# Reordering the drain of a linear-attention stage ahead of a routed feed-forward stage

### Which function is being tuned?

```python
h = layernorm(x) * (1 + ca) + sa                 # sa..gb: six rows a batch, from silu(c) @ wmod
# linear attention, 16 heads of width 8, causal prefix sums over the tokens
q, k = relu(q * gate) ** 2 + eps, relu(k * gate) ** 2 + eps
num  = einsum('bhd,bhdm->bhm', q_t, cumsum(k_t v_t))
den  = einsum('bhd,bhd->bh', q_t, cumsum(k_t)) + eps
x = x + ga * ((num / den) @ W_proj + b_proj)
h = layernorm(x) * (1 + cb) + sb
scores = einsum('btd,ed->bte', h, gate_w)        # 8 experts
p = softmax(top_2(scores))
x = x + gb * sum_e p_e * ((silu(h @ w1_e) * (h @ w2_e)) @ w3_e)
```

### Which lines change?

The weight units leave the drain of the last batches. They are put behind the last rows of h: four units, then the counts of the second group, then eight units; they take turns in four PSUM banks instead of two. The head sums of the last batch are called ahead of the scores of batch B-3, and its projection ahead of the transposes of batch B-2. The groups of the routing become 5 and 3 batches instead of 6 and 2, and its last part (links 10 to 25) is cut into three pieces, so that the routing comes in five; copies of scores, and the exponentials of ACT, stand between them in a new order.

```diff
-    GROUPS = ((0, 6 * NT), (6 * NT, 8 * NT))
+    GROUPS = ((0, 5 * NT), (5 * NT, 8 * NT))
...
-        unit_bank = [m_bank if u < 4 or u % 2 else x_bank for u in range(UNITS)]
+        unit_bank = [bank[4 + u % 4] for u in range(UNITS)]
...
             h2_of(B - 3)
-            take_unit(0)
-            take_unit(1)
+            scale_of_x2(B - 2)
             row_of_h2(B - 3)
-            take_unit(2)
-            scale_of_x2(B - 2)
-            take_unit(3)
             h2_of(B - 2)
-            take_unit(4)
+            scale_of_x2(B - 1)
             row_of_h2(B - 2)
-            scale_of_x2(B - 1)
-            take_unit(5)
-            take_unit(6)
+            exp_of_difference(0)
             h2_of(B - 1)
-            take_unit(7)
             row_of_h2(B - 1)
-            exp_of_difference(0)
-            for u in range(8, UNITS):
+            for u in range(4):
                 take_unit(u)
             exp_of_difference(1)
+            for u in range(4, UNITS):
+                take_unit(u)
...
             stats_of_x2(B - 2)
             mean_of_x2(B - 2)
-            copy_scores(B - 3)
-            dve.wait_ge(s["more_ready"], 5)
             route(0, 0, 6)
             divide(B - 1)
             route(0, 6, 10)
             add_x(B - 1)
             stats_of_x2(B - 1)
             mean_of_x2(B - 1)
+            copy_scores(B - 3)
+            route(0, 10, 13)
             copy_scores(B - 2)
-            route(0, 10, LINKS)
+            route(0, 13, 19)
+            route(0, 19, LINKS)
             copy_scores(B - 1)
             route(1, 0, 6)
             route(1, 6, 10)
-            route(1, 10, LINKS)
+            route(1, 10, 13)
+            route(1, 13, 19)
+            route(1, 19, LINKS)
...
                 if u == 0:
                     pe.wait_ge(s["w_in"], 16 * 2 * E)
+                    wait(pe, "score_done", B)
+                    wait(pe, "h2row_done", B)
+                    wait(pe, "x2_done", B)
                     wait(pe, "lnden_done", B)
-                if unit_bank[u] is x_bank:
-                    wait(pe, "x2_done", B)
-                wait(pe, "unit_done", u if u < 5 else u - 1)
+                wait(pe, "unit_done", u - 3)
...
             rows_of_h2(B - 4)
             x2_transposes(B - 3)
-            prepare(0)
+            head_sums(B - 1, 1)
             scores(B - 3)
-            prepare(1)
             rows_of_h2(B - 3)
-            prepare(2)
-            head_sums(B - 1, 1)
-            prepare(3)
+            project(B - 1)
             x2_transposes(B - 2)
-            project(B - 1)
             scores(B - 2)
-            prepare(4)
             rows_of_h2(B - 2)
-            prepare(5)
-            prepare(6)
             x2_transposes(B - 1)
-            prepare(7)
             scores(B - 1)
             rows_of_h2(B - 1)
-            for u in range(8, UNITS):
+            count_pairs(0)
+            for u in range(4):
                 prepare(u)
-            count_pairs(0)
             count_pairs(1)
+            for u in range(4, UNITS):
+                prepare(u)
```

More of the change, by code:

```diff
@@ L1012, in route @@
                     dve.tensor_reduce(other, ra, AX.X, ALU.min).then_inc(s["route"], 1)
-                if to == LINKS:
+                if first <= 10 < to:
                     mine(10)
@@ L1021, in route @@
                                       two_.unsqueeze(2).to_broadcast(four), ALU.add).then_inc(s["route"], 1)
+                if first <= 13 < to:
                     mine(13)
                     pairs_of(pair[:, :, t0:t1].rearrange("p c n -> p n c"), both28[:, t0:t1, :], "route")
+                if to == LINKS:
                     wait(dve, "ratio_done", n + 1)
```

### Where does the old version spend its time?

One profiled execution on the slowest core, in us unless ns is written; L12 is line 12 of the kernel. 1 busy time (PEld: TensorE's weight loads), 2 busy tenths in 40 slices (PEclk: granted clock), 3 DMA queues, 4 the chain that ended last, 5 costly groups with the idle time before them and its releaser, 6 DMA issues.

```text
span 387.6 us, 6865 instructions
## 1 busy us (share of the span) xinstructions
PE 324.3 (84%) x1902; PEld 222.0 (57%) x1902; DVE 268.6 (69%) x704; ACT 235.2 (61%) x427; POOL 220.5 (57%) x219
## 2 busy tenths in 40 slices
PE   0997699997999898777985808699999999999970
PEld 0752132332333333314454607599999999999970
DVE  2643699996988798887344698156566877777671
ACT  1547878885879576531333310287888888888840
POOL 3102499999999999989433021777403742333331
PEclk9999899998999899987568755599999999999995
DMA  4892941000010101101002200456401310000000
GB/s 132 228 258 5 78 105 32 27 3 28 0 29 17 37 3 55 42 14 54 27 0 84 37 3 0 118 160 165 123 3 29 92 42 30 30 23 27 24 29 14
DMA packets 28882, 21.36 MB, mean 55 GB/s; under 512 B 7063, under 2 KB 25902, under 8 KB 28846
## 3 DMA queue, kind: packets, MB, share of 16 engines
q1 hardware_dynamic: 25728, 12.39, 14.4%
q0 software_dynamic: 3072, 8.52, 7.8%
q10 hardware_dynamic: 46, 0.01, 0.0%
HBM read 14.50 MB, written 8.52 MB: 59 GB/s over the span
## 4 chain that ended last, share of the span: by engine, by line
PE 24%; issue 13%; POOL 10%; DVE 8%; DMA 1%; ACT 1%; POOLq 0%; DVEq 0%; ACTq 0%
PE psum L1514 11%; POOL out_dram L451 6%; POOL xn L397 2%; PE psum L1525 2%; PE psum L1526 2%; PE psum L1373 2%; DVE in_slot L1150 2%; POOL qkv_j L382 1%; PE psum L1400 1%; DVE kvsum L904 1%; PE psum L1332 1%; PE psum L1340 1%; DMA blk<-token_rows,token_of 1%; PE psum L1495 1%; PE psum L1384 1%
## 5 line engine op out<-in xcount | busy, mean ns | idle before, releaser
L1514 PE MATMUL psum<-x_all,w_now 128*128 x728 | 98.2, 279 | 0.8 <-DVE x_all L1174 0.8
L1514 PEld LDWEIGHTS psum<-x_all,w_now 128*128 128x128 f32 x728 | 90.5, 195 | 1.2 <-issue 1.1
L904 DVE TENSOR_TENSOR_SCAN kvsum<-rho,psum 128x512 f32<-128x512 f32 x64 | 76.2, 1207 | 16.4 <-POOL qkv_j L382 13.4
L382 POOL TENSOR_TENSOR qkv_j<-kvsum,qk_k 128x512 f32<-128x512 f32 x64 | 84.3, 1339 | 2.5 <-DVE kvsum L904 1.3
L728 ACT ACTIVATE w_now<-w_both 128x768 f32 x91 | 76.0, 836 | 12.0 <-DVE table L1160 11.9
L451 POOL DMA_INDIRECT out_dram<-blk,token_of x32 | 31.1, 973 | 65.9 <-DVE blk L1184 65.0
L1207 DVE TENSOR_TENSOR hid<-act_h,psum 128x256 f32<-128x256 f32 x91 | 38.1, 419 | 25.8 <-ACT act_h L750 24.9
L750 ACT ACTIVATE act_h<-psum 128x256 f32<-128x256 f32 x91 | 34.9, 383 | 27.6 <-PE psum L1514 27.5
L1323 PE MATMUL psum<-vT,selv 32*128 32x512 f32 x128 | 37.0, 653 | 7.4 <-DVE kvsum L904 5.1
L440 POOL DMA_INDIRECT blk<-token_rows,token_of x32 | 30.9, 966 | 18.8 <-issue 9.4
L1168 DVE SCALAR_TENSOR_TENSOR blk<-psum,blk 128x128 f32 x91 | 28.5, 313 | 15.4 <-issue 11.2
(11 more groups left out here) (219 smaller groups left out, 579.2 us busy)
## 6 DMA issues: line engine op xcount, KB each, us to landing
w_nat<-in_L_ffn_w_dram SPq DMA_DIRECT2D x8, 256.0 KB, 4.2
token_rows<-gb_rows SPq DMA_DIRECT2D x8, 256.0 KB, 12.3
token_rows<-x_all SPq DMA_DIRECT2D x8, 256.0 KB, 2.4
token_rows<-h_row SPq DMA_DIRECT2D x8, 256.0 KB, 3.4
w_nat<-in_L_ffn_w_dram SPq DMA_DIRECT2D x8, 128.0 KB, 4.6
x_all<-in_L_attn_x_dram SPq DMA_DIRECT2D x1, 512.0 KB, 3.9
blk<-token_rows,token_of POOLq DMA_INDIRECT x32, 3.2
out_dram<-blk,token_of POOLq DMA_INDIRECT x32, 2.2
```

The lines of the kernel that those rows point to most:

```text
L382: pool.tensor_tensor(qkv_j[j][:, :], kvsum[g % NK][:, :], qk_k[n % 2][:, :], ALU.mult)\
L904: dve.tensor_tensor_scan(kvsum[g % NK][:, :], rho[n % 2][:, :], rep_bank(n, j), 0.0, ALU.mult, ALU.add).then_inc(s["kvsum_done"], 1)
L1514: last = pe.matmul(bank[i % 3][:, c_ * 128:(c_ + 1) * 128], w_now[i % NW][:, c_ * 128:(c_ + 1) * 128], x_flat[:, bass.ds(xs[i], 128)], sta ...
```

### How long did it take before?

| what | before |
|---|---|
| median time | 387.19 us |
| time of the profiled execution | 389.43 us |
| span of its trace | 387.6 us |
| granted clock of PE, mean of the span | 0.899 |
| busy PE, DVE, ACT, POOL | 324.3, 268.6, 235.2, 220.5 us |
| last prefix scan of the attention ends | 186.33 us |
| transposes of one weight unit on PE, at 191.55 us and at 204.17 us | 1.06 us, 0.63 us |
| copy of one weight unit by ACT | 0.60 us |
| residual of the last batch, its statistics, its means | 0.69, 0.87, 0.38 us |
| first gather of token rows issued | 243.10 us |
| first matmul of the visits | 247.84 us |

### What did the forecast say?

No engine full; a chain of waits bounds the drain up to the scan over the counts. Moving that scan from 222.73 to 218.3 us gains 4.4 us, kept to the end: 382.8 us predicted, range 380.6 to 385.3 us.

### Faster or slower?

The edit saved 2.5% of the run time.

The changed kernel takes 376.99 us, the median of 4 runs (376.59 to 382.34), against 387.16 us for the kernel before; a fifth run took 378.79 us. The ratio is 0.9745 (interval 0.9713 to 0.9777). A second set of 4 runs gave 379.04 us (376.6 to 381.69) against 388.84 us, ratio 0.9756 (0.9639 to 0.9874).

A forecast was written before the change was run, and what follows sets the result against it.

The forecast's parts named there:

- The last layer norm: On POOL in the drain: start at 202.2 us instead of 206.44, a gain of 4.2 us.
- an earlier scan over the counts: End of the drain: scan starts near 218.3 us instead of 222.73, 4.4 us gained, what follows unchanged.
- The head sums were put at 191.8 us: Last batch on PE: called early, the sums run from about 191.8 to 193.7 us instead of being reached at 197.19.
- The new wait that it named: Transposes of B-2 need the copy of the scores of B-3, which now comes behind the means; no size given.
- the way from the end of the head sums to the end of the projection: On PE: scores and rows of h of B-3, then the projection, from 193.7 us to near 197.7 us.
- four units took 1.91 us, not 2.5 us: On PE ahead of the second counts: four weight units take about 2.5 us, and those counts start near 216 us.
- the second exponential: On ACT behind the four unit copies, ahead of the scan over the counts: near 217 us.
- The low clock that it feared for counts and units: PE stays at the low clock after gaps: counts and units take about 11.4 us instead of 7, time 388.2 us.
- the head sums behind three units: On PE before the change: products ready at 188.63 us, sums reached only at 197.19 us behind three weight units.
- the row that it quoted for the layer norm: Profile rows cited for the last layer norm's start at 202.2 us instead of 206.44, 4.2 us gained.

The follow-up runs named there:

- order on TensorE and ScalarE together: Kernel before with head sums and projection called earlier on TensorE and both scales ahead of the weight copies on ScalarE; 384.91 us, ratio 0.9952.
- the kernel with one line of ScalarE moved: Kernel before with the scale of the layer norm of B-2 put ahead of the first weight copy on ScalarE; 383.18 us, ratio 0.9953.

### Why the direction was right and the size was not

**The main cause.** The drain of the attention became 7.3 us shorter (36.40 to 29.09 us from the last prefix scan to the scan over the counts; 28.98 us in a second trace), with everything behind it as long as before. TensorE's mean granted clock in the drain was 0.71 before and 0.70 after, so a higher clock is not the reason. It was a chain of short steps on four engines, many of them issued late because of their place in an engine's queue. TensorE was busy for 13.85 of the first 14 us of the drain before, but three weight units, which nothing in this chain needs, were among its work, and ScalarE's small instructions stood behind the copies of these units. The last layer norm on POOL started 20.11 us behind the prefix scan and now starts at 13.96 us, which is 6.15 of the 7.3 us. The way from the last scores to the scan fell from 8.91 to 7.79 us.

**Several moves share it.** Two waits met at the projection of the last batch. One ran from ScalarE's scale of the layer norm of B-2 over POOL to the transposes that stood ahead of the projection. The other ran from the head sums, which stood behind three weight units, over the division. Adding the parts one after the other to the kernel before gives drains of 36.40 us before, 33.98 us with the weight units alone moved, 31.18 us with the two scales early as well, 29.79 us with the routing split in 5 and 3 batches on top, and 29.09 us with head sums and projection early too, which is the whole change. The steps are 2.4, 2.8, 1.4 and 0.7 us. Only the middle three traces are alike in granted clock at the start of the drain (about 0.7 in the first 2 us and 1.00 in the next 2); the first and the last stood at 0.50 for the first 6 us, so 2.8 us for the scales and 1.4 us for the routing are shown, and 2.4 and 0.7 us hold a change of the clock as well. The shortest run of each of these kernels (383.99, 383.99, 381.12, 380.07 and 376.59 us) gives steps of 0, 2.9, 1.1 and 3.5 us, which agrees for the middle two and not for the others. Taken out of the whole change instead, the late scales alone lengthen the drain to 31.99 us, although the clock was higher in its first 8 us. The early scale of B-2 alone, put into the kernel before, already gave a drain of 29.56 us, but with the clock at 1.00 where it had been 0.50: there the wait and the clock are not told apart.

**The parts need each other.** With the old split of 6 and 2 batches, the early head sums ended at 190.46 us and the division came 3.7 us later, since DVE first had to copy and rank the scores of B-3. With 5 and 3 batches it follows within 0.1 us. Likewise, with the routing of before, order on TensorE and ScalarE together gave a drain of 29.82 us and the early scale alone 29.56 us, at nearly the same granted clock: the early sums brought nothing while the division was blocked.

**Where the prediction was right.** It expected a faster kernel through an earlier scan over the counts, a gain that everything behind the scan keeps; it came (164.87 and 164.89 us from the scan to the end). The head sums were put at 191.8 us and started at 191.97 us. The new wait that it named is there: the transposes of B-2 waited 2.34 us for the copy of the scores of B-3. In the changed kernel the chain does run as forecast, from the head sums over scores, rows of h and projection to the residual and the means, with no gap above 0.1 us from 192.04 to 198.39 us.

**Where it failed: the lengths of the steps.** It had the scan over the counts at 218.3 us; the trace has 215.71 us, a gain of 7.0 us and not 4.4 us. The term of its sum that was most wrong is the way from the end of the head sums to the end of the projection: it charged 4.0 us (193.7 to 197.7 us), and measured are 2.4 us (193.91 to 196.28 us). It did not say how the 4.0 us are made up; the durations of the trace before give them, 1.88 us for the scores and 1.06 us for the rows of h, both at a granted clock of 0.50, and 1.06 us for the projection. After the change the clock was 0.51 during the head sums and 1.00 from their end to the end of the projection, and scores took 1.06 us and rows of h 0.63 us. The last layer norm therefore started at 200.58 us and not at 202.2 us, which is 1.6 of the missing 2.6 us. The other 1.0 us is behind the scores: four units took 1.91 us, not 2.5 us, and the second exponential came at 214.24 us, not near 217 us, because ScalarE copied the four units in 2.06 us right behind TensorE. The low clock that it feared for counts and units came only in part: 0.50 from 200.6 to 210.6 us, and 1.00 during the four units.

**Where it failed: the cause.** It said that no engine is full and put the gain down to the head sums behind three units. In the kernel before, the projection did not wait for them in the end: the division was done at 199.88 us, and the projection started at 202.22 us, behind transposes that waited for POOL's layer norm, which waited for ScalarE's scale. With head sums and projection put back late and all else as changed the drain was 29.79 us, so 6.6 of the 7.3 us were there without them; the clock rose earlier in that trace, so their price at a like clock is not shown. The 9.78 us for which POOL waited on the scale stood in the row that it quoted for the layer norm, and it did not use it. That scale needed 0.5 us of ScalarE, its input was complete at 187.50 us, and it was issued at 197.78 us. The Trainium skill says on its page "PSUM — Partial Sum Buffer", section "Engine vs sequencer instructions", that the queues of ScalarE, VectorE and GpSimd are strictly first in, first out; the trace agrees, with 10.3 us for a ready instruction behind copies that were not.

**Where it failed: the range.** It reached from 380.6 to 385.3 us, and its sum came out at 382.8 us from one trace. Runs of one kernel lie several us apart: the kernel before took 384.0 to 389.2 us in runs whose mean granted clock was 0.89 to 0.91, and the attention loop, with the same instructions, ended between 183.8 and 188.8 us in the traces. The sum had no term for this. Against the first median of 387.2 us the 7.3 us of the drain alone give 379.9 us, already below the range. The further 2.9 us of the medians are in no trace. They fit a difference between groups of runs: near a granted clock of 0.91 both kernels have a lower group, 384.0 to 384.9 us before and 376.6 to 377.1 us after, 7.4 to 7.8 us apart, and the first medians set the lower group of the changed kernel against runs of 386.97 to 387.49 us of the one before. As either kernel also has runs near that clock outside its group, this is an inference.

**What stays open.** No trace shows a run of the changed kernel at 376.6 us, so where in it time is saved is not shown. With parts of the change taken out or left out, the median rose by more than the drain: with eight weight units put back it was 382.56 us at a drain of 26.99 us, with order on TensorE and ScalarE changed alone 384.91 us at 29.82 us, with head sums and projection late 384.9 us at 29.79 us. In these three traces the attention loop, which no edit touches, ended at 188.6 to 188.8 us, against 186.33 us before; why, no run shows. And the kernel with units moved and scales early had a median of 388.08 us, with six of 8 runs at clocks of 0.870 to 0.890, though the run that was traced, at 0.906, took 381.12 us with a drain of 31.18 us. Whether the clocks differed by chance or through the edit, these runs don't tell. So it is shown how the drain became shorter, and not that each part of the change is worth its time in every run.

### What carries over to other kernels?

In a stage that is bound by waits, read for each wait not only who ended it but when its input was complete: here a 0.5 us instruction that was ready stood behind copies that were not, and another engine waited 9.78 us for it. Put such instructions ahead of what waits, and look for the wait that ends next: in this kernel early head sums brought the drain nothing as long as the division behind them was held up by the routing. Compare such edits by the stretch that they touch and by traces of like granted clock, as medians of a kernel whose runs lie several us apart can differ by more than the edit is worth.

### What did the runs show of the hardware?

Two traces show TensorE's clock in the drain with and without the weight units in its gaps. From 2 us behind the last prefix scan, the kernel with one line of ScalarE moved, whose eight weight units fill the gaps of the drain, shows (columns: stretch, length, busy us and count of PE, PEld, DVE, ACT, POOL, then granted clock, DMA share, GB/s):

```profile
188.40:192.40 4.00, 3.52 (x29) 3.03 (x28) 0.54 (x2) 2.96 (x8) 1.61 (x3) 1.00 0.21 66
192.40:196.40 4.00, 3.75 (x31) 2.43 (x29) 3.61 (x10) 2.76 (x5) 1.86 (x3) 1.00 0.00 0
196.40:200.40 4.00, 3.08 (x26) 2.61 (x24) 3.79 (x15) 2.32 (x7) 0.69 (x1) 1.00 0.51 146
200.40:204.40 4.00, 0.74 (x7) 0.74 (x8) 1.48 (x6) 0.22 (x2) 3.21 (x4) 1.00 0.21 57
```

and the kernel with units moved and scales early, which has no units there, shows over the same 16 us of its drain

```profile
185.80:189.80 4.00, 3.08 (x20) 2.71 (x20) 0.23 (x2) 2.18 (x5) 1.65 (x3) 0.83 0.23 66
189.80:193.80 4.00, 4.00 (x18) 1.84 (x17) 3.64 (x10) 1.07 (x2) 1.89 (x3) 0.50 0.00 0
193.80:197.80 4.00, 2.73 (x19) 2.49 (x17) 3.06 (x15) 0.73 (x4) 0.00 (x0) 0.82 0.25 70
197.80:201.80 4.00, 0.00 (x0) 0.00 (x0) 2.55 (x8) 0.56 (x2) 3.82 (x4) 0.61 0.43 129
```

0.50 is the level of 1.2 GHz and 1.00 that of 2.4 GHz. With the units there the clock stayed at the upper level over these 16 us and the drain was 29.56 us; without them it fell to 0.50 at about 188.4 us, after TensorE had been busy for 0.14 of the 1.06 us from 186.90 to 187.96 us, and the drain was 31.18 us, although fewer matmuls stood in it. These runs make no rule of it: with eight units put back into the changed kernel the clock still fell and was 0.50 from 12 to 18 us of the drain, and the kernel before, with TensorE busy for 13.85 of the first 14 us of its drain, had 0.50 all that time. The Trainium skill says on its page "TensorE: Matmul & The Clock Gate", section "What's actually happening", that the gate is set by how busy the engine has been recently. The fall behind the pause agrees with it; the 4.00 us at 0.50 with TensorE busy throughout, in the second fence, and the 14 us of the kernel before do not show it.
